# Attention steps in pairs, with one expert tile's two layers side by side in a score bank

**Profiler page.** How to read it: one execution, slowest core, us unless ns; L and a number is a source line. 1 busy time by engine, 2 the same in 40 slices (tenths; PEclk the granted TensorE clock), 3 DMA queues, 4 the chain that set the end, 5 groups by cost and what they waited for, 6 DMA issues and landing times.

```text
span 617.1 us, 12160 instructions
## 1 busy us (share of the span) xinstructions
PE 566.1 (92%) x4620; PEld 239.3 (39%) x4620; DVE 303.2 (49%) x1002; ACT 502.2 (81%) x552; POOL 246.7 (40%) x303
## 2 busy tenths in 40 slices
PE   8899959788999999999999999999999999989774
PEld 6333202123455444444445444434434544434111
DVE  4865785774434343455453333355444443333582
ACT  2699978688877888788887888887888788878993
POOL 4399700109855323464623333255633233231000
PEclk9999998799999999999999999999999999999997
DMA  6158410013443434332343353432243334340721
GB/s 245 31 157 238 127 34 2 1 71 115 163 138 141 139 133 155 117 137 98 129 165 109 142 176 112 144 145 97 105 175 130 144 133 160 119 163 19 289 92 38
DMA packets 35583, 77.56 MB, mean 126 GB/s; under 512 B 6576, under 2 KB 16864, under 8 KB 35008
## 3 DMA queue, kind: packets, MB, share of 16 engines
q1 hardware_dynamic: 30160, 65.80, 29.7%
q0 software_dynamic: 4544, 9.32, 5.1%
q10 hardware_dynamic: 816, 1.61, 0.7%
HBM read 17.36 MB, written 8.85 MB: 42 GB/s over the span
## 4 chain that ended last, share of the span: by engine, by line
PE 72%; ACT 13%; DVE 9%; issue 4%; DMA 1%; ACTq 0%; DVEq 0%
PE acc L673 28%; ACT ring L886 13%; PE aside_bank L717 12%; PE sc L639 10%; PE aside_bank L727 10%; PE aside_bank L706 3%; PE aside_bank L566 2%; PE aside_bank L736 2%; DVE work L1255 1%; DVE blocks L1055 1%; PE aside_bank L550 1%; DVE xn L1188 1%; DVE rotated L1232 1%; PE sc L566 1%; DMA wr<-L_attn_W_k 1%
## 5 line engine op out<-in xcount | busy, mean ns | idle before, releaser
L886 ACT ACTIVATE ring<-sc 128x1024 f32<-128x1024 f32 x512 | 489.0, 1040 | 90.0 <-PE sc L639 80.3
L673 PE MATMUL acc<-ring,v 128*9 128x512 f32 x2048 | 271.4, 602 | 26.2 <-ACT ring L886 12.1
L491 POOL DMA_INDIRECT work<-normed,token x71 | 71.5, 1008 | 222.6 <-DVE work L1249 197.3
L1255 DVE TENSOR_SCALAR work<-aside_bank,xn 128x128 f32<-128x128 f32 x284 | 79.9, 344 | 113.4 <-PE aside_bank L717 111.0
L639 PEld LDWEIGHTS sc<-qs,ks 32*128 32x128 f16 x1024 | 26.0, 91 | 229.3 <-ACT ring L886 202.6
L639 PE MATMUL sc<-qs,ks 32*128 32x512 f16 x1024 | 102.3, 388 | 4.4 <-ACT ring L886 2.4
L501 POOL DMA_INDIRECT token_out<-work,token x71 | 71.1, 1001 | 42.4 <-DVE work L1249 19.4
L717 PE MATMUL aside_bank<-work,xn 128*128 128x128 f32 x568 | 82.1, 288 | 1.1 <-DVE rotated L1232 0.6
L717 PEld LDWEIGHTS aside_bank<-work,xn 128*128 128x128 f32 x568 | 68.7, 191 | 17.4 <-issue 17.4
L727 PE MATMUL aside_bank<-xn,work 128*128 128x128 f32 x568 | 75.1, 275 | 0.0
L727 PEld LDWEIGHTS aside_bank<-xn,work 128*128 128x128 f32 x568 | 71.4, 196 | 0.3 <-DVE work L1255 0.3
(11 more groups left out here) (184 smaller groups left out, 329.6 us busy)
## 6 DMA issues: line engine op xcount, KB each, us to landing
xn<-w_all SPq DMA_DIRECT2D x71, 579.0 KB
w_all<-L_ffn_W SPq DMA_DIRECT2D x16, 256.0 KB, 5.1
qs<-hl SPq DMA_DIRECT2D x60, 64.0 KB
ks<-hl SPq DMA_DIRECT2D x60, 64.0 KB
x<-L_attn_x SPq DMA_DIRECT2D x4, 512.0 KB, 8.4
normed<-xn SPq DMA_DIRECT2D x4, 512.0 KB, 3.4
xn<-token_out SPq DMA_DIRECT2D x2, 1024.0 KB, 6.0
w_all<-token_out SPq DMA_DIRECT2D x2, 1024.0 KB, 10.6
```

The source lines that it names most:

```text
L491: pool.indirect_dma_start(out=xt[t % TILE_BUFFERS], out_offset=None, in_=xh_d[:, :], in_offset=bass.IndirectOffsetOnAxis(ap=token[:, 0, t: ...
L673: last = nc.tensor.matmul(acc[32 * j:32 * j + VW, :], v9[:, b, kb, 4 * g + j, :], ring[:, (2 * n + j // 2) % UNITS, j % 2, :], start=(kb = ...
L886: nc.scalar.activation(ring[:, (2 * n + u) % UNITS, :, :], sc[score_pair(2 * n + u)][:, :].rearrange("p (h c) -> p h c", h=2), ACT.Exp, sc ...
L1255: last = nc.vector.tensor_scalar(hT[t % 2][:, c, :], bank[0][:, c * P:(c + 1) * P], w_tile[t % 3][:, B1_AT + c:B1_AT + c + 1], 0.0, ALU.ad ...
```

**Starting point.**

| | before |
|---|---|
| time, median of 3 | 619.22 us |
| the profiled execution | 618.98 us, span 617.1 us |
| TensorE (PE) busy over the span | 566.1 us, 92% |
| ScalarE (ACT) busy over the span | 502.2 us, 81% |
| VectorE (DVE), GpSimd (POOL) busy | 303.2 us, 246.7 us |
| 300 to 350 us: PE, ACT busy | 48.74, 40.90 us |
| 550 to 580 us: PE, ACT busy | 27.22, 26.45 us |
| 200 to 560 us: ACT idle before its exps | 61.2 us, 55.0 of it released by scores |
| 200 to 560 us: PE idle before the turn of a tile (L706) | 3.8 us |

**Reference program.**

```python
x = L0_attn_x                                        # (4, 1024, 128) float32, 16 heads of 8
xn = _layernorm(x, axis=-1)
# _L0_attn_ref(xn, ...)
Q = apply_rope(proj(W_q), pos, inv_freq)
K = apply_rope(proj(W_k), pos, inv_freq)
V = proj(W_v)
scores = jnp.einsum('bhqd,bhkd->bhqk', Q, K) / jnp.sqrt(jnp.float32(DK))
attn = jax.nn.softmax(scores, axis=-1)
out = jnp.einsum('bhqk,bhkd->bhqd', attn, V)         # then out @ W_o.T
# _L0_ffn_ref(xn, ...): E = 8 experts, top 2 of them for each token, F = 512
w, idx = jax.lax.top_k(xf @ Wg, K)                   # then softmax over the two
normed = xhat[None, :, :] * gamma[:, None, :] + beta[:, None, :]
h = jax.nn.relu(jnp.einsum('end,edf->enf', normed, W1) + b1[:, None, :])
out = jnp.einsum('enf,efd->end', h, W2) + b2[:, None, :] + xf[None, :, :]
y = jnp.einsum('ne,end->nd', cw, out)                # cw: the two softmax weights by expert
x = x + attention + experts
```

**Change tried.** From step 54 on, TensorE's steps go in pairs: scores, a whole tile (layer one of tile k, the turn of tile k + 1, layer two of tile k - 1), scores, and then both steps' weightings. The turn and layer two write into the score buffer that is unused at that time (`SPARE`); scores wait for the exps that last read their buffer (`NEED`) and, after a tile, for VectorE to have taken it. The ring of exps has 6 places for 4, tiles' weights have 4 buffers for 3, and W1 is read from DRAM for every tile while the rest of the weights stays in SBUF. VectorE takes the sums of a finished group ahead of relu and divides after it; some pieces move by a few steps to even ones.

```diff
-UNITS = 4
+UNITS = 6
...
-FFN_FROM, FFN_TO = 53, 237
+FFN_FROM = 54
...
-FIRST, SECOND = {}, {}
-for n in range(FFN_FROM, FFN_TO):
-    used = len(FIRST) + len(SECOND)
-    due = (n + 1 - FFN_FROM) * 2 * SLOT_TILES
-    if n not in TAKEN and used * (FFN_TO - FFN_FROM) < due:
-        (SECOND if used % 2 else FIRST)[n] = used // 2
-assert len(SECOND) == SLOT_TILES
...
+TILE_AT = {n: k for k, n in enumerate([n for n in range(FFN_FROM, STEPS, 2) if n not in TAKEN][:SLOT_TILES + 1])}
+TILE_STEP = {k: n for n, k in TILE_AT.items()}
+FFN_TO = TILE_STEP[SLOT_TILES] + 2
+PAIRS = range(FFN_FROM, FFN_TO, 2)
...
+PROJECT_AT = {PER_BATCH * (b + 1) + 2 * (h + 1): (b, h) for b in range(B - 1) for h in range(2)}
...
-PLAIN_AT.update({PER_BATCH * b + n: (b + 1, r) for b in range(1, B - 1) for r, n in enumerate((36, 41, 45, 50))})
+PLAIN_AT.update({PER_BATCH * b + n: (b + 1, r) for b in range(1, B - 1) for r, n in enumerate((34, 38, 42, 46))})
...
-def score_pair(k):
-
-    return k % 2 if k < 4 else (k - 2) % 3
+def score_homes():
+
+
+    home, need, spare, order = [], [], {}, [0, 1]
+    last = {0: -1, 1: -1, 2: -1}
+    for n in range(STEPS):
+        if n == 2:
+            order = [2] + order
+        before = n - 2 if n - 2 in TILE_AT else None
+        for u in range(2):
+            pair = next(k for k in order if before is None or k != spare[before])
+            order.remove(pair)
+            order.append(pair)
+            home.append(pair)
+            need.append(last[pair] + 1)
+            last[pair] = 2 * n + u
+        if n - 1 in TILE_AT:
+            spare[n - 1] = order[0]
+            SPARE_NEED[n - 1] = last[order[0]] + 1
+    return home, need, spare
+
+
+SPARE_NEED = {}
+HOME, NEED, SPARE = score_homes()
...
-                pair = sc[score_pair(2 * n + u)]
+                pair = sc[HOME[2 * n + u]]
...
             def weights(t):
                 e = sp.value_load(owner[0:1, t:t + 1], min_val=0, max_val=E - 1)
-                if t >= 3:
-                    sp.wait_ge(bank_taken[0], USE["two", t - 3])
-                sp.dma_start(w_tile[t % 3], w_all[:, bass.ds(e, 1), :].rearrange("p o w -> p (o w)")
-                             ).then_inc(w_in[t % 3], 16)
+                if t >= WEIGHT_BUFFERS:
+                    rows_are_out(sp, t - WEIGHT_BUFFERS)
+                k = t % WEIGHT_BUFFERS
+                sp.dma_start(w_tile[k][:, 0:F], w1_d[bass.ds(e, 1), :, :].rearrange("o p f -> (o p) f")
+                             ).then_inc(w_in[k], 16)
+                sp.dma_start(w_tile[k][:, F:W_LEN], w_rest[:, bass.ds(e, 1), :].rearrange("p o w -> p (o w)")
+                             ).then_inc(w_in[k], 16)
...
-            def layer_two(t):
-                pe.wait_ge(bank_taken[0], USE["one", t])
-                enter_bank(0, "two", t)
-                if t + 1 < SLOT_TILES:
-                    turn_tile(t + 1)
-                for c in range(FC):
-                    last = nc.tensor.matmul(bank[0][:, 0:D], hT[t % 2][:, c, :],
-                                            w_tile[t % 3][:, W2_AT + c * D:W2_AT + (c + 1) * D],
-                                            start=(c == 0), stop=(c == FC - 1))
-                last.then_inc(bank_full[0], 1)
+            def layer_two_and_turn(k, n):
+                home = sc[SPARE[n]]
+                pe.wait_ge(e_ok, SPARE_NEED[n])
+                if k + 1 < SLOT_TILES:
+                    last = turn_tile(home, k + 1)
+                if k > 0:
+                    t = k - 1
+                    pe.wait_ge(bank_taken[0], USE["one", t])
+                    for c in range(FC):
+                        last = nc.tensor.matmul(home[:, P:2 * P], hT[t % 2][:, c, :],
+                                                w_tile[t % WEIGHT_BUFFERS][:, W2_AT + c * D:W2_AT + (c + 1) * D],
+                                                start=(c == 0), stop=(c == FC - 1))
+                last.then_inc(tile_full, 1)
+
+            def tile(k, n):
+                if k < SLOT_TILES:
+                    layer_one(k)
+                layer_two_and_turn(k, n)
...
-                        pe.wait_ge(e_ok, 2 * n + 1)
+                        pe.wait_ge(e_ok, NEED[2 * n + 3])
+                        if n - 2 in TILE_AT:
+                            pe.wait_ge(tile_taken, TILE_AT[n - 2] + 1)
...
-                        weigh(n)
+                        if n - 1 in PAIRS:
+                            weigh(n - 1)
+                        if n not in PAIRS:
+                            weigh(n)
...
+            def rows_and_columns(k, n):
+                home = sc[SPARE[n]]
+                v.wait_ge(tile_full, k + 1)
+                if k > 0:
+                    t = k - 1
+                    wait(v, y_out[t % TILE_BUFFERS], 16 * (t // TILE_BUFFERS))
+                    last = nc.vector.tensor_tensor(ys[t % TILE_BUFFERS], home[:, P:2 * P],
+                                                   w_tile[t % WEIGHT_BUFFERS][:, B2_AT:B2_AT + D], ALU.add)
+                if k + 1 < SLOT_TILES:
+                    last = columns(home, k + 1)
+                last.then_inc(tile_taken, 1)
...
-                    tail(n // KB - 1)
+                    take_sums(n // KB - 1)
+                if TILE_AT.get(n, SLOT_TILES) < SLOT_TILES:
+                    relu(TILE_AT[n])
+                if n in TILE_AT:
+                    rows_and_columns(TILE_AT[n], n)
+                if n % KB == 0 and n > 0:
+                    divide(n // KB - 1)
```

More of the change, by code:

```diff
@@ L55 @@
 W2_AT, B1_AT, GA_AT, BE_AT, B2_AT = F, 2 * F, 2 * F + FC, 2 * F + FC + 1, 2 * F + FC + 2
-LATE_E = 4
+REST = W_LEN - F
+WEIGHT_BUFFERS = 4
 SCALE = 1.0 / math.sqrt(DK)
@@ L71 @@
 XH_AT = 18
-ROUTE_AT, RANKS_AT, SLOTS_AT, GATES_AT = 21, 24, 24, 46
+ROUTE_AT, RANKS_AT, SLOTS_AT, OWNER_AT, GATES_AT = 21, 24, 24, 24, 46
 INVERT_AT = {n: g for g, n in enumerate((34, 36, 39, 41, 43, 45, 47, 49))}
@@ L77 @@
 PLAIN_AT = {n: (1, r) for r, n in enumerate((38, 44, 48, 51))}
-PLAIN_AT.update({PER_BATCH * b + n: (b + 1, r) for b in range(1, B - 1) for r, n in enumerate((36, 41, 45, 50))})
+PLAIN_AT.update({PER_BATCH * b + n: (b + 1, r) for b in range(1, B - 1) for r, n in enumerate((34, 38, 42, 46))})
 BRANCH_AT = 62
-PROJECT_AT = {PER_BATCH * (b + 1) + 3 + 2 * h: (b, h) for b in range(B - 1) for h in range(2)}
+PROJECT_AT = {PER_BATCH * (b + 1) + 2 * (h + 1): (b, h) for b in range(B - 1) for h in range(2)}
 PROJECT_AT[STEPS - 4] = (B - 1, 0)
-FFN_FROM, FFN_TO = 53, 237
 NORM_AT = {PER_BATCH * b - 6: b for b in range(1, B)}
 FLAG_AT = {PER_BATCH * b - 4: b for b in range(1, B)}
+FFN_FROM = 54
 TAKEN = [n for at in (PLAIN_AT, NORM_AT, FLAG_AT, PROJECT_AT) for n in at]
-FIRST, SECOND = {}, {}
-for n in range(FFN_FROM, FFN_TO):
-    used = len(FIRST) + len(SECOND)
-    due = (n + 1 - FFN_FROM) * 2 * SLOT_TILES
-    if n not in TAKEN and used * (FFN_TO - FFN_FROM) < due:
-        (SECOND if used % 2 else FIRST)[n] = used // 2
-assert len(SECOND) == SLOT_TILES
[L100 to L103, removed]
+TILE_AT = {n: k for k, n in enumerate([n for n in range(FFN_FROM, STEPS, 2) if n not in TAKEN][:SLOT_TILES + 1])}
+TILE_STEP = {k: n for n, k in TILE_AT.items()}
+FFN_TO = TILE_STEP[SLOT_TILES] + 2
+PAIRS = range(FFN_FROM, FFN_TO, 2)
+SINE_AT = {n + 1: piece for n, piece in PLAIN_AT.items()}
+SQUARE_AT = {n + 5: piece for n, piece in PLAIN_AT.items() if piece[0] > 1}
 SQUARE_AT.update({n: (1, r) for r, n in enumerate((50, 55, 56, 57))})
-LAST_STEP = {t: n for n, t in SECOND.items()}
-SPLIT_ROUND = {piece: -1 if piece == (1, 0) else 3 if n < FFN_FROM else 5 + min(t for t in LAST_STEP if LAST_STEP[t] >= n)
+SPLIT_ROUND = {piece: -1 if piece == (1, 0) else 3 if n < FFN_FROM else 5 + min(k for k, step in TILE_STEP.items() if step > n)
                for n, piece in SINE_AT.items()}
-WEIGHTS_AT = {n: t + 3 for n, t in SECOND.items() if t + 3 < SLOT_TILES}
-LOAD_AT = max(SECOND) + 2
+WEIGHTS_AT = {n: k + 3 for n, k in TILE_AT.items() if k >= 1 and k + 3 < SLOT_TILES}
+LOAD_AT = TILE_STEP[SLOT_TILES] + 2
 MERGE_AT = {LOAD_AT + 4 + 3 * b: b for b in range(B)}
@@ L135, in bank_uses @@
             ("turn", TURN_AT), ("values", VALUES_AT), ("invert", INVERT_AT), ("plain", PLAIN_AT), ("norm", NORM_AT),
-            ("bound", FLAG_AT), ("out", PROJECT_AT), ("one", FIRST), ("two", SECOND)) if n in at]
+            ("bound", FLAG_AT), ("out", PROJECT_AT), ("one", TILE_AT)) if n in at and at.get(n) != SLOT_TILES]
         pieces += [(name,) for name, at in (("wo", WO_AT), ("rows", COLUMNS_AT), ("ranks", RANKS_AT),
-                                            ("tile", FFN_FROM - 1)) if n == at]
+                                            ("first tile", FFN_FROM - 1)) if n == at]
         assert len(pieces) <= 1
@@ L146 @@
 USE = bank_uses()
-def turned_in(t):
-    return USE["two", t - 1] if t else USE["tile",]
-def score_pair(k):
-    return k % 2 if k < 4 else (k - 2) % 3
+def score_homes():
[18 more added lines that the diff above has]
+HOME, NEED, SPARE = score_homes()
```

(74 more changed lines are left out.)

14 lines of the change are left out of this document (7 added, 7 removed).

**Estimate beforehand.** TensorE was taken as the bound before; after, exp waits nearly cancel the change-over saving: 72 tile pairs at 4.84 us plus 20 at 3.9 us make 426 us against 430 us, tail unchanged. Forecast 615 us, between 606 and 627 us.

**After the run.** Run time went down by 3.2%.

The changed kernel takes 600.51 us (median of 4 runs, 598.04 to 601.58) beside 619.96 us for the kernel before (now the median of 4 runs, 618.95 to 620.86): a ratio of 0.9681, 95% interval 0.9645 to 0.9718.

A forecast was written before the change was run, and what follows sets the result against it.

The forecast's parts named there:

- What bounds the stretch: In the stretch where the change acts, TensorE is the bound: 154 steps in 360 us, 2.34 us a step, little waiting.
- The saving: In a tile's pair, six change-overs between kinds of matmul become four, at about 0.1 us each: about 0.2 us saved.
- Its starting point: TensorE's time for a tile with its two steps before the change: 4.78 us, from 2.39 us a step with half a tile.
- The new wait for the exps: Second scores of a pair need both exps of the step before: 2.65 us against 2.4, a stall of 0.2 to 0.25 us.
- the 0.28 us: Time by which TensorE follows an exp's end, read as 584.51 against 583.29 plus 0.94; last term of the 2.65 us.
- Pairs without a tile: The 20 pairs of steps without a tile are held by four exps, 3.9 us each.
- The path to a slower kernel: Change-overs free, tile pair 4.94 us, lone exps 1.02 us: 72 pairs cost 13 us more, kernel 628 us; slower 0.30.
- The prediction's sum: For the 184 steps with the change: 72 x 4.84 + 20 x 3.9 = 426 us, against 430 us before.

**Why the prediction was wrong.**

The forecast was 615 us, between 606 and 627 us; the changed kernel takes 600.51 us, and the kernel before 619.96 us.

The cause of the gain: between kinds of matmul TensorE loses time, and the change has fewer such change-overs. In three kernels ScalarE made exps of half the columns, so that in a tile's pair hardly anything waited for them. There the same matmuls took 4.85 us a tile with six change-overs (scores, half a tile, weighting, twice over), 4.70 us with the tile in one piece, and 4.58 us with both weightings together as well. The kernel before stood at 4.85 us and the changed one stands at 4.59 us, and 71 tiles x 0.26 us is 18.5 us of the 19 us measured.

- **What bounds the stretch: right for the kernel before.** TensorE bound it, and ScalarE's total of 502 us did not change. In the kernel after, a tile's pair is bound by TensorE and by the exps alike.
- **The saving: right in kind, and too small.** The prediction gave a pair about 0.2 us for two change-overs fewer, an estimate; the runs show 0.27 us, 0.12 us for the weightings and 0.15 us for the tile. Its starting point was 0.07 us too low, since it doubled the step with layer one (2.39 us) where the other, with the turn and layer two, takes 2.46 us.
- **The new wait for the exps: this step failed, by its size.** In the change the second scores of a pair wait for both exps of the step before. The prediction took 0.43 us from scores to ScalarE's start, 1.94 us for two exps and 0.28 us from an exp's end to TensorE, 2.65 us, against 2.4 us of TensorE's own work, and let the difference eat the saving. The first two terms held. The third is 0.05 to 0.06 us: in the changed kernel the two exps end at 470.65 us and the scores start at 470.70 us. The wait is 2.43 us long, the same as the work ahead of it, so in the regular pairs it costs 0.01 us at most. With two of the four matmuls of layer two left out, TensorE's work shrank by 0.49 us a tile, and the scores still came 2.43 us apart, in a kernel of 603.75 us: that run measured the wait alone. The 0.22 us too much over 72 pairs are 16 us.
- **Where the 0.28 us came from: a misread row.** It was read in the tail, where a weighting starts at 584.51 us and the exp that it waits for at 583.29 us. From the row of ten exps (9.42 us) the mean spacing, 0.94 us, was taken for the length of that exp. But in a row of exps the next begins before the last is over, and this one lasted 1.17 us, as the four from 582.4 to 585.1 us show (shortest, median and longest in ns):

```profile
L886 ACT ACTIVATE ring<-sc x4: 1155/1173/1192, 582.4 to 585.1; 128x1024 f32<-128x1024 f32 x4
```

  So the weighting follows the exp's end, 583.29 + 1.17 = 584.46 us, by 0.05 us, the same as the scores in a pair. The whole 0.23 us is the misreading.
- **Pairs without a tile:** 20 x 3.9 = 78 us was said, 75.6 us measured; in a regular one four exps in a row run at 0.92 us each, 3.67 us.
- **The path to a slower kernel**, with change-overs that are free and a longer wait, was wrong on both counts; it ended at 628 us, 1 us outside the range that was given. The wait does matter when its place is wrong: with each weighting put back behind its own scores the kernel took 621.35 us, all of the gain gone, since the step without a tile then waits 0.20 us for one exp (1.51 us, and 1.30 us with half exps) on top of the lost 0.11 us. With the tile in halves too, and so with the six change-overs of the kernel before, the new banks, buffers and order on VectorE gave 634.73 us, 15 us slower than before. They make the pairs possible; no run shows a gain from them alone.

The prediction's sum was 426.5 us for the 184 steps with the change, where 412.9 us were measured; 348.5 - 337.3 = 11.2 us of the difference are the tile pairs, 2.4 us the others. With 2.43 us for the wait the same sum gives 72 x 4.62 + 78 = 411 us. That it then comes within 2 us is in part luck: the sum has no term for the irregular waits, 0.10 us a pair or 7 us in all, and the pairs without a tile are 2.4 us too dear in it.

The Trainium skill has a sentence that bears on the cause: in "TensorEngine Tiling (Array Packing)", Key Properties: "Changing tiling mode (not just tile) drains the TensorE". Here scores use 32 rows, weightings 9 columns in each of four column groups, and the tile all of the array, and the runs agree, with 0.12 to 0.15 us for each change-over saved. They do not single out the drain. At a change-over the first weight load also starts with the first matmul (within 0.01 us), and where the turn follows layer one, which is no change-over, 0.11 us ahead of it; no run parts the two. The Trainium skill also says, in "TensorE: Matmul & The Clock Gate", under "Step-by-step: what each phase is for", that in a stream the drain of one matmul overlaps the fill of the next; the 16 weighting matmuls in 1.84 us, where twice 8 take 1.96 us, agree with that.

**What to carry to other kernels.**

Where an engine is the bound and its kinds of matmul alternate, count the change-overs in a period as work and price them by two rows: a group alone and two of the group together. Before charging a wait, lay the chain that it waits for beside the engine's own work in the same interval; the cost is only what sticks out, and here 0.23 us too much in one latency, 72 times over, is about the distance between 615 and 600 us. Take the end of an instruction from its own listed duration, and not from the mean spacing of a merged row: here 1.17 us and 0.94 us. And when a piece of work moves to another step, look at every queue that it passes: with the tile in halves a later sum on GpSimd held ScalarE, and TensorE then idled for 1.5 us before its scores in each of six pairs without a tile.

**What was not expected of the hardware.**

- Scores follow the end of the exp that they wait for by 0.05 to 0.06 us, while ScalarE starts 0.43 us after the start of four parallel score matmuls that last 0.39 us.
- The loop of scores, one exp and scores again is 1.51 us, and was seen in all kernels with full exps; it is a floor under a light step, whose own work may be 1.30 us.
- In the tail before, the exps start 0.9 us apart, and the listed duration of one grows from 1.06 us (at 575.15 us) to 1.23 us (at 587.81 us), where one alone lasts 1.02 us.
- After the change the tile pair is bound by two chains of the same length (2.42 and 2.43 us): taking 35 us of matmuls out (half of layer two) made nothing faster.
